# A band-weight copy moved from VectorE to ScalarE in a fused attention and mixture-of-experts kernel

### Which function is being tuned?

```python
x_pad = jnp.pad(inputs, ((0, 0), (pl, pr), (0, 0)))        # K = 16, pl = 7, pr = 8
idx = jnp.arange(T)[:, None] + jnp.arange(K)[None, :]
proj = x_pad @ w2
local_proj = proj[:, idx]
q = inputs @ w1
score = jnp.squeeze(jnp.tanh(local_proj + q[:, :, None, :]) @ v, -1)
weight = jax.nn.softmax(score, axis=-1)
local = x_pad[:, idx]
output = jnp.einsum('btk,btkh->bth', weight, local)
...
x = x + _layernorm(_L0_attn_ref(_layernorm(x, axis=-1), w1, w2, v), axis=-1)
x = x + _layernorm(_L0_ffn_ref(_layernorm(x, axis=-1), ...), axis=-1)
```

### Which lines change?

The copy of the transposed band from PSUM (`ptb`) to SBUF (`wtb`), 128 partitions by 256 or 384 bf16 elements, is issued on ScalarE as an activation with the function Copy. It waits for the same events as before, and the next transposes and the band matmuls wait for it on ScalarE's semaphore.

```diff
@@ -505,10 +505,10 @@
                         evt = P.add("tensor", utr,
                                     waits=[state[f"ub{blk}"], ev_tb_last],
                                     inc="t")
-                        evw = P.add("vector", lambda e, wi=wi, n=len(kaps):
-                                    e.tensor_copy(
-                            wtb[wi][:, 0:n * 128], ptb[:, 0:n * 128]),
-                            waits=[evt, wtb_free[wi]], inc="v")
+                        evw = P.add("scalar", lambda e, wi=wi, n=len(kaps):
+                                    e.activation(
+                            wtb[wi][:, 0:n * 128], ptb[:, 0:n * 128], AF.Copy),
+                            waits=[evt, wtb_free[wi]], inc="s")
                         ev_tb_last = evw
                         state[f"wt{blk}"] = evw
                     return f
```

### Where does the old version spend its time?

The page is one execution under the profiler, slowest core; times in us unless marked ns, Lnnn a source line. Parts: engine busy times, 40 slices in busy tenths (PEclk is TensorE's granted clock), DMA queues, the critical chain, the costliest instruction groups (busy, mean ns, idle before and its releaser), DMA issues.

```text
span 3109.2 us, 31723 instructions; the slowest of 8 cores (3099.5 to 3109.2 us)
## 1 busy us (share of the span) xinstructions
PE 2497.0 (80%) x11522; PEld 1114.8 (36%) x11522; DVE 1153.3 (37%) x2258; ACT 600.1 (19%) x597; POOL 505.5 (16%) x550
## 2 busy tenths in 40 slices
PE   1654554641298999999999999599999999999995
PEld 0221221210143444444444444244444444444442
DVE  4264646466324323333233222532222222222225
ACT  2554636370111111110111100101011011011010
POOL 0000000000022231221222222022223123123120
PEclk9886877875599999999999999699999999999997
DMA  7000000002076796696797788369669669679763
GB/s 171 1 1 0 1 1 1 1 0 20 1 69 62 66 95 61 65 86 63 67 86 69 68 81 75 76 65 93 61 65 97 62 63 92 63 65 87 71 64 73
DMA packets 626055, 179.41 MB, mean 58 GB/s; under 512 B 618608, under 2 KB 619760, under 8 KB 625904
## 3 DMA queue, kind: packets, MB, share of 16 engines
q0 software_dynamic: 621344, 160.55, 54.8%
q1 hardware_dynamic: 4560, 16.84, 1.6%
HBM read 329.48 MB, written 8.39 MB: 109 GB/s over the span
## 4 chain that ended last, share of the span: by engine, by line
PE 72%; DVE 12%; ACT 9%; issue 3%; DMA 2%; DVEq 1%; ACTq 0%; SPq 0%; POOLq 0%
PE py L1000 21%; PE pg L910 12%; PE pu L926 12%; PE py L910 10%; PE py L926 10%; ACT tanb L403 6%; DVE uwide L480 3%; PE pq L321 2%; PE pq L342 1%; DMA wdb<-wd 1%; DVE bnb L154 1%; PE psc L412 1%; DVE argb L397 1%; DMA x<-x 1%; DVEq L62 1%
## 5 line engine op out<-in xcount | busy, mean ns | idle before, releaser
L1000 PE MATMUL py<-hpr,wdb 128*128 128x512 bf16 x3168 | 709.2, 386 | 48.2 <-DVE hpr L949 40.4
L1000 PEld LDWEIGHTS py<-hpr,wdb 128*128 128x128 bf16 x3168 | 311.5, 99 | 435.3 <-issue 83.3
L910 PE MATMUL pg<-xm_fm,wgb 128*128 128x512 bf16 x1728 | 394.8, 382 | 3.0 <-DVE cwb L858 3.0
L926 PE MATMUL pu<-xm_fm,wub 128*128 128x512 bf16 x1728 | 390.6, 379 | 0.0
L896 POOL DMA_DIRECT2D wgb<-wg x176 | 156.2, 887 | 1347.1 <-DVE x L587 756.6
L941 DVE TENSOR_TENSOR t1b<-sgb,pu 128x1024 bf16<-128x1024 bf16 x108 | 131.9, 1222 | 527.0 <-PE pu L926 527.0
L910 PE MATMUL py<-xm_fm,wgb 128*128 128x512 bf16 x1440 | 325.5, 379 | 0.0
L926 PE MATMUL py<-xm_fm,wub 128*128 128x512 bf16 x1440 | 325.5, 379 | 0.0
L1018 DVE SCALAR_TENSOR_TENSOR yfm<-py,yfm 128x1024 f32<-128x1024 f32 x128 | 156.8, 1225 | 450.7 <-PE py L1000 442.3
L937 ACT ACTIVATE sgb<-pg 128x1024 bf16<-128x1024 f32 x108 | 110.6, 1024 | 993.5 <-PE pg L910 993.4
L412 PE MATMUL psc<-tanb,vspb 128*16 128x512 bf16 x512 | 157.3, 438 | 176.2 <-ACT tanb L403 175.9
(11 more groups left out here) (119 smaller groups left out, 1294.6 us busy)
## 6 DMA issues: line engine op xcount, KB each, us to landing
wgb<-wg POOLq DMA_DIRECT2D x176, 256.0 KB, 5.2
wub<-wu POOLq DMA_DIRECT2D x176, 256.0 KB, 5.2
wdb<-wd POOLq DMA_DIRECT2D x128, 352.0 KB, 6.3
x<-x SPq DMA_DIRECT2D x4, 2048.0 KB, 26.4
out<-osc SPq DMA_DIRECT2D x16, 512.0 KB, 2.6
wgb<-wgs POOLq DMA_DIRECT2D x22, 256.0 KB, 5.1
wub<-wus POOLq DMA_DIRECT2D x22, 256.0 KB, 5.2
wdb<-wds POOLq DMA_DIRECT2D x16, 352.0 KB, 5.7
```

The lines of the kernel that those rows point to most:

```text
L910: last = e.matmul(gb[:, gg * 512:(gg + 1) * 512], wgb[sl][:, c * 128:(c + 1) * 128], xm_fm[:, c * T + tof + gg * 512: c * T + tof + (gg + ...
L926: last = e.matmul(ub[:, gg * 512:(gg + 1) * 512], wub[sl][:, c * 128:(c + 1) * 128], xm_fm[:, c * T + tof + gg * 512: c * T + tof + (gg + ...
L1000: last = e.matmul(pbank[pyn][:, gg * 512:(gg + 1) * 512], wdb[sl][:, ic * 128:(ic + 1) * 128], hpr[:, ic * TH + gg * 512: ic * TH + (gg + ...
```

### What were the times without the change?

| | before |
|---|---|
| timed runs | 3110.20 and 3304.53 us (median 3207.36) |
| the profiled execution's own time | 3110.81 us |
| its span, slowest core (range of the cores) | 3109.2 us (3099.5 to 3109.2) |
| TensorE matmul busy | 2497.0 us, 80% |
| VectorE busy | 1153.3 us, 37% |
| ScalarE busy | 600.1 us, 19% |
| mean granted TensorE clock of each core | 0.910 to 0.911 |

### What was predicted before the run?

The prediction took attention's alternating TensorE and VectorE chain as the place of the gain, with TensorE's matmuls bounding everything behind. Savings of 17 us (projection stages) and 3 us (last tail) gave 3110.8 - 20 = 3090 us, range 3074 to 3105.

### What happened to the run time?

The kernel after took 3094.71 us (median of 11 runs), the kernel before 3111.99 us (median of 10, taken beside it). The forecast was 3090 us, 3074 to 3105.

What follows compares the result with a forecast made beforehand.

Steps and rivals of the forecast that it cites:

- VectorE stood at a copy that waited for TensorE: Attention: VectorE, in program order, waits for transposes before each copy, 2.39 and 8.37 us in one stage, delaying the next band.
- The saving in the projection stages: Three projection stages: bands start 2.3 and 4.7 us earlier; about 4.8 us a stage plus one for clock, 17 us in all.
- The last tail was put at 3 us: Last tail, nothing interleaved: each of four blocks loses copy and transposes ahead of it, 0.36 + 0.5 us; 3 us.
- ScalarE's copy was charged nothing: Attention: ScalarE's copy takes about 0.5 us but falls where ScalarE waits for TensorE, so no cost.
- The rival way for the change to end slower: ScalarE's in-order waits delay projection-bank evictions; 16 copies of 0.5 us on the path, 8 us, no gain: 3119 us; no separate chance.
- One us a stage for TensorE's clock: Projection stages: TensorE need not come back from idle at the lower clock; one us more saved per stage.
- The wait and the work: VectorE in attention: the 16 copies moved to ScalarE cost it neither their 358 ns nor the wait for transposes.
- Everything behind attention moves along: After attention: everything is bound by TensorE's matmuls and moves with it, with no further gain or loss counted.

### Why was the prediction right?

The attention part goes through four spans of 512 tokens. A span's weighted sum is made for four blocks of 128 tokens: VectorE builds a band, TensorE transposes it, the transposed band is copied, TensorE multiplies it into two output banks, VectorE takes statistics and empties the banks. For the first three spans this is interleaved with the next span's projections on TensorE (the three projection stages); the last span's is the last tail. Attention is measured below from the end of the first span's scores to the first expert matmul, as a mean of the 8 cores: 662.1 us before, 644.4 us after. Waits, stalls and busy times are those of core 1.

**VectorE stood at a copy that waited for TensorE, and this wait was the main cost: right.** The main cause of the 17.3 us is the copy's place in VectorE's order. In the kernel before, VectorE waited 88.2 us in all for TensorE's transposes at the 16 copies of the transposed band; 12 of them, with 53.7 us of these waits, stood ahead of the next block's band build, the other four ahead of other work of VectorE. TensorE in turn waited 51.5 us for VectorE to empty the output banks, a chain that begins with that band build. With the copy on ScalarE the band build no longer waits for the transposes but only for its buffer and VectorE's own work before it, and the wait of TensorE falls to 37.7 us. The cause is shown by putting the wait alone back on VectorE, with no work in it and the copy still on ScalarE: the time returned to 3110.66 us, 0.9994 (0.9983 to 1.0005) of the kernel before, and attention from 644.4 to 659.7 us, 15.3 of the 17.7 us that the change had saved. The other way round, leaving the copy on VectorE and issuing it later in its order (all but each span's first) saved 8.8 us of attention, with VectorE's work unchanged. The Trainium skill, page "PSUM — Partial Sum Buffer", section "Engine vs sequencer instructions", says that the queues of ScalarE, VectorE and GpSimdE are strictly first in, first out; by that rule, the trace agrees: the band build did not start while the copy ahead of it waited, up to 11.32 us.

**The saving in the projection stages was put at 17 us: the mechanism right, the size a little high.** The forecast took one stage, found 2.3 us for TensorE's first stall ahead of a band matmul, 2.47 us for the second and one us of clock, 5.8 us, and multiplied by three: 17.4, put down as 17. In that stage the stalls fell by 2.17 us (6.20 to 4.03) and 2.17 us (2.47 to 0.30), and the stage became 5.1 us shorter: 0.7 less than forecast, which three times over is 2 of the 3 us by which the term was too high. The other us is the multiplication. In the other two stages the second stall had been only 1.58 and 1.53 us long, so less could go: those stages gained 4.5 and 4.7 us. Together that is 14.3 us. The rows of the other stages would have shown the second part, not the first.

**The last tail was put at 3 us: right.** Each block was to lose the copy and the transposes ahead of it, 0.36 + 0.5 us, since the band must still wait for its buffer; four times this is 3.4 us, which the forecast rounded down. It measured 2.8 us. Rows of the kernel after show the clearing of the band's buffer, with which the build begins (L474), waiting for the end of the band matmul and starting ahead of the copy on ScalarE (start us, us, what [idle before <-releaser]):

```profile
708.30 0.38 DVE L474 MEMSET uwide<- 128x384 bf16 x1 [3.08 <-PE pB L524]
708.50 0.49 ACT L509 ACTIVATE wtb<-ptb 128x384 bf16<-128x384 bf16 x1 [13.42 <-PE ptb L500]
```

**ScalarE's copy was charged nothing: right.** It takes 494 ns against VectorE's 358 ns for 384 columns, 2.1 us more over 16 copies, and next to nothing of it is on the path: with ScalarE's copy done twice, attention took 644.8 us instead of 644.4, and the kernel 3093.09 us against 3094.71. The rival way for the change to end slower, in which ScalarE's copies hold up the evictions behind them, did not happen; even the eviction close behind a doubled copy still waited 0.33 us for TensorE.

**One us a stage for TensorE's clock: about right in sum.** The projection and band matmuls are 3.6 us shorter in busy time (135.5 to 131.9), against 3 us forecast. The stage that the forecast took became 0.8 us shorter beyond its two stalls.

**The wait and the work are not two separate savings.** The prediction named both as taken from VectorE. With the wait in place the 0.36 us of work hardly count: putting the wait back leaves attention 2.4 us below before, where the 16 copies are 5.6 us of work. With the wait gone work does count: a second buffer clearing, a step of 0.56 us in each of the 16 band builds, made attention 10.6 us longer, more than its own 9.0 us. So taking away the work alone saves 2.4 us. What taking away the wait alone saves was not measured cleanly: the two kernels with little or no wait but with VectorE's work back saved 7.0 us (with the second clearing, more work than the copies were) and 8.8 us (with the copy later in the order, one wait a span left and the last copy in the way of the last band matmul). Either of them and the 2.4 us stay well below the 17.7 us of the change. A good part of what is beyond the sum is TensorE's clock: the projection and band matmuls were busy 135.5 us before and 131.9 after, but 136.2 with the copy later, 136.1 with the second clearing and 135.8 with the wait put back, so only the whole change has this gain of about 4 us. The last of the three projection stages shows it. In the kernel after it took 74.5 us; with the copy merely moved later in VectorE's order 78.0, of which about 2.1 us are matmuls at the lower clock. Granted clock of TensorE over 5 us from the end of its long stall ahead of a band matmul on (stretch, its length, PE busy us, PEclk, DMA share, GB/s), first with the copy moved later, then the kernel after:

```profile
552.00:557.00 5.00, 4.69 (x12) 0.50 0.01 3
```

```profile
549.00:554.00 5.00, 4.82 (x15) 0.66 0.01 3
```

0.50 is the lower of the two levels, 1.2 GHz, for the whole stretch; 0.66 fits an engine that was back at 2.4 GHz for a third of it.

**Everything behind attention moves along: right.** The expert part took 2256.9 us before and 2256.5 after (mean of the cores).

### What carries over to other kernels?

Look for an instruction that waits for another engine and stands, in its own engine's order, ahead of work whose inputs are ready; the idle time before it in the trace says what may be won, and what the work behind it must wait for next says how much of that is real (here 88.2 us of idle time gave 17.7). Moving it to an engine that is idle at that moment gave more here than issuing it later on the same engine (17.7 us against 8.8), since it also takes its work off the chain and leaves no copy in another's way. Before multiplying one stage's stall by the number of stages, read the same rows in each of them; and expect that a part of the stall stays (here 0.30 of 2.47 us).

### What did the runs show of the hardware?

What TensorE loses at the lower clock behind a stall does not go by the length of the stall. In the last projection stage the next group of 8 matmuls took 3.26 us behind a stall of 4.28 us (kernel after) and 3.62 us behind one of 4.48 us (copy later in the order), and the pair after it 0.95 and 1.06 us. But in the kernel before, the longest of these stalls was followed by the shortest group, and the pair after it took only 0.59 us:

```profile
565.17 1.01 PE L524 MATMUL pB<-xn,wtb 128*128 128x512 bf16 x2 [6.57 <-DVE bbuf L560]
565.98 2.90 PE L321 MATMUL pq<-xnw,w1s 128*128 128x512 bf16 x8
568.72 0.59 PE L524 MATMUL pB<-xn,wtb 128*128 128x512 bf16 x2
```

How long the lower clock lasts is not fixed by the program either: with the second buffer clearing, span 3's projection stage took 71.4 to 71.5 us on three cores, 71.9 on one and 72.5 on four. A part of this lies behind stalls of the same length; core 0, then core 1, of one execution:

```profile
382.03 1.01 PE L526 MATMUL pB<-xn,wtb 128*128 128x512 bf16 x2 [4.59 <-DVE bbuf L562]
382.84 3.62 PE L321 MATMUL pq<-xnw,w1s 128*128 128x512 bf16 x8
386.25 0.96 PE L526 MATMUL pB<-xn,wtb 128*128 128x512 bf16 x2
387.05 1.89 PE L321 MATMUL pq<-xnw,w1s 128*128 128x512 bf16 x8
```

```profile
387.05 3.62 PE L321 MATMUL pq<-xnw,w1s 128*128 128x512 bf16 x8
390.47 1.06 PE L526 MATMUL pB<-xn,wtb 128*128 128x512 bf16 x2
391.32 2.21 PE L321 MATMUL pq<-xnw,w1s 128*128 128x512 bf16 x8
```

On core 1 the stall ahead of these was 4.57 us. The Trainium skill, page "TensorE: Matmul & The Clock Gate", section "What's actually happening", says that the number of matmuls at the lower clock differs from run to run of one kernel; the trace agrees in kind, though what it shows is a difference between the cores of one execution.

The expert part, whose code no experiment touched, took 2256.1 to 2258.6 us (mean of the cores) in four kernels and 2261.0 and 2261.4 us in the two with the buffer cleared twice and with the copy moved later. No run here tells why; it is why those two kernels measured 3 to 5 us slower than their attention part alone would make them. The three score stages together took 1.2 to 1.5 us more than in the kernel after (273.4) in the three kernels in which VectorE had the work or the wait back, and 273.6 us with ScalarE's copy done twice; the cause of this is open too.
